# Transposing the gathered rows of a mixture-of-experts layer by DMA

## What was changed

SyncE transposes each tile of gathered rows with one DMA from SBUF to SBUF. XG has three buffers where it had four, XGT three where it had two (the third in the place of the fourth XG). A transfer of columns for tile a+3 is issued behind the store of tile a's results, in SyncE's order. The next gather into an XG buffer waits until the transfer that reads it has landed. TensorE's transposes and VectorE's copies are gone.

```diff
     EX = place("EX", [128, 1024], BF16, AT0 + 24576)
     WO0 = top[0]
     WO = place("WO", [128, 8192], BF16)
-    XGT = [place(f"XGT{i}", [128, 1024], BF16, WO0 + 8192 + 2048 * i) for i in range(2)]
     YB = [place(f"YB{i}", [128, 1024], BF16, WO0 + 12288 + 2048 * i) for i in range(2)]
     RT0 = top[0]
     RT = place("RT", [128, 4096], BF16)
@@ -337,7 +336,9 @@
     TB = place("TB", [128, 4096], BF16, LR0)
     RG = place("RG", [128, 2048], F32, EGM0)
     GI = place("GI", [128, 2048], I32, EGM0)
-    XG = [place(f"XG{i}", [128, 1024], BF16, EGM0 + 2048 * i) for i in range(4)]
+    XG = [place(f"XG{i}", [128, 1024], BF16, EGM0 + 2048 * i) for i in range(3)]
+    XGT = [place(f"XGT{i}", [128, 1024], BF16, at)
+           for i, at in enumerate((WO0 + 8192, WO0 + 8192 + 2048, EGM0 + 6144))]
     ZA = [place(f"ZA{i}", [128, 1024], F32, at) for i, at in enumerate((WO0, WO0 + 4096, LR0))]
     YP = [place(f"YP{i}", [128, 1024], BF16, at) for i, at in enumerate((KGZ0, KGZ0 + 2048, RT0, RT0 + 2048))]
     MM = place("MM", [128, 144], BF16)
@@ -414,9 +415,8 @@
     s_eid = sem("tile_expert_ready")
     s_ew = [sem(f"expert_landed{i}") for i in range(8)]
     s_eb = [sem(f"expert_converted{i}") for i in range(6)]
-    s_rg = [sem(f"rows_gathered{i}") for i in range(4)]
-    s_xgt = sem("rows_transposed")
-    s_xgc = sem("row_columns_ready")
+    s_rg = [sem(f"rows_gathered{i}") for i in range(3)]
+    s_xgc = [sem(f"row_columns_landed{i}") for i in range(3)]
     s_y = sem("expert_psum_full")
     s_yr = sem("expert_psum_read")
     s_yd = [sem(f"expert_rows_stored{i}") for i in range(2)]
@@ -540,12 +540,20 @@
         converted_load(6)
 
         e.wait_ge(s_ix, 1)
-        for i in range(4):
-            e.wait_ge(s_rg[i], 16)
+
+        def row_columns(a):
+            e.wait_ge(s_rg[a % 3], 16 * (a // 3 + 1))
+            e.dma_start_transpose(XGT[a % 3][:].rearrange("p (c r) -> p c r", r=128), XG[a % 3][:]
+                                  ).then_inc(s_xgc[a % 3], 16)
+
+        for a in range(3):
+            row_columns(a)
         converted_load(7)
         for a in range(NS):
             e.wait_ge(s_yr, a + 1)
             e.dma_start(y_d[128 * a:128 * (a + 1), :], YB[a % 2][:]).then_inc(s_yd[a % 2], 16)
+            if a + 3 < NS:
+                row_columns(a + 3)
 
         for t in range(last_beside, NT):
             e.wait_ge(s_o, t + 1)
@@ -637,11 +645,11 @@
                allow_small_or_imprecise_dtypes=True).then_inc(s_tab, 1)
 
         def gather_rows(a):
-            if a >= 4:
-                e.wait_ge(s_xgt, a - 3)
-            e.indirect_dma_start(XG[a % 4][:], None, x1_d[:, :],
+            if a >= 3:
+                e.wait_ge(s_xgc[a % 3], 16 * (a // 3))
+            e.indirect_dma_start(XG[a % 3][:], None, x1_d[:, :],
                                  IndirectOffsetOnAxis(ap=RI[:, R_ID + a:R_ID + a + 1], axis=0)
-                                 ).then_inc(s_rg[a % 4], 16)
+                                 ).then_inc(s_rg[a % 3], 16)
 
         def gather_results(t):
 
@@ -1013,30 +1021,18 @@
         e.wait_ge(s_ec, 1)
         e.matmul(rk[0:1, 384:384 + NS], EC[:, 0:1], ident[:, 0:NS], start=True, stop=True).then_inc(s_er, 1)
 
-        def gathered_transposes(a):
-            e.wait_ge(s_rg[a % 4], 16 * (a // 4 + 1))
-            if a >= 2:
-                e.wait_ge(s_xgc, a - 1)
-            for ci in range(NC):
-                i = e.transpose(mp_t[a % 2][:, 128 * ci:128 * (ci + 1)],
-                                XG[a % 4][:, 128 * ci:128 * (ci + 1)], ident)
-            i.then_inc(s_xgt, 1)
-
-        gathered_transposes(0)
         e.wait_ge(s_eid, 1)
         for a in range(NS):
-            if a + 1 < NS:
-                gathered_transposes(a + 1)
             if a < 8:
                 e.wait_ge(s_ew[a], 16)
             v = e.value_load(RI[0:1, R_EI + a:R_EI + a + 1], min_val=0, max_val=7 * EWS)
-            e.wait_ge(s_xgc, a + 1)
+            e.wait_ge(s_xgc[a % 3], 16 * (a // 3 + 1))
             if a >= 2:
                 e.wait_ge(s_yr, a - 1)
             for ci in range(NC):
                 for half in range(2):
                     i = e.matmul(mp[a % 2][:, 512 * half:512 * (half + 1)],
-                                 XGT[a % 2][:, 128 * ci:128 * (ci + 1)],
+                                 XGT[a % 3][:, 128 * ci:128 * (ci + 1)],
                                  EW[:, DynSlice(v + (1024 * ci + 512 * half), 512)],
                                  start=(ci == 0), stop=(ci == NC - 1))
             i.then_inc(s_y, 1)
@@ -1634,12 +1630,6 @@
         step(e.tensor_scalar(RF[:, R_W2:R_W2 + 16], RF[:, R_W1:R_W1 + 16], -1.0, 1.0, ALU.mult, ALU.add))
         e.wait_ge(s_v, cv.n)
 
-        def columns2(a):
-            e.wait_ge(s_xgt, a + 1)
-            if a >= 2:
-                e.wait_ge(s_y, a - 1)
-            e.tensor_copy(XGT[a % 2][:], mp_t[a % 2][:]).then_inc(s_xgc, 1)
-
         def first_choice(t):
             e.wait_ge(s_yg[t], 32)
             if t >= 3:
@@ -1660,10 +1650,7 @@
             e.tensor_scalar(RF[:, st:st + 1], RF[:, st + ST_MEAN:st + ST_MEAN + 1], -1.0, None,
                             ALU.mult).then_inc(s_vr, 1)
 
-        columns2(0)
         for a in range(NS):
-            if a + 1 < NS:
-                columns2(a + 1)
             if a in SUM_AT:
                 first_choice(SUM_AT[a])
                 second_choice(SUM_AT[a])
```

## The program it belongs to

```python
x = _layernorm(x + attention(x))
logits = xf @ gate_w.T
w, sel = jax.lax.top_k(logits, 2)
w = softmax(w)
expert_out = einsum('nc,edc->ned', xf, expert_w)
out = einsum('ne,ned->nd', w_full, expert_out)   # w_full: w at the two chosen experts
x = _layernorm(x + out)
```

## Baseline

| | before |
|---|---|
| median of 3 runs | 537.38 us |
| the profiled execution, its own time | 536.79 us |
| its span on the slowest core | 534.9 us |
| PE busy | 469.1 us, 88% |
| DVE busy | 327.3 us, 61% |
| ACT busy | 277.7 us, 52% |
| POOL busy | 272.1 us, 51% |
| DMA | 91.62 MB, mean 171 GB/s |
| chain of waits, PE's share | 78% of the span, 24% in the experts' matmuls (L1038) |

### One profiled run, no edit

How to read it: one execution, slowest core, us unless ns; L and a number is a source line. 1 busy time by engine, 2 the same in 40 slices (tenths; PEclk the granted TensorE clock), 3 DMA queues, 4 the chain that set the end, 5 groups by cost and what they waited for, 6 DMA issues and landing times.

```text
span 534.9 us, 10097 instructions; the slowest of 8 cores (531.7 to 534.9 us)
## 1 busy us (share of the span) xinstructions
PE 469.1 (88%) x3741; PEld 230.4 (43%) x3741; DVE 327.3 (61%) x663; ACT 277.7 (52%) x391; POOL 272.1 (51%) x298
## 2 busy tenths in 40 slices
PE   0899989999999999999999995259999999999920
PEld 0656743343444443444433343235555555555510
DVE  8387966654777676667655568821111766766774
ACT  0135259897766676767888814002222454554453
POOL 8203026667775776766778890042234545544330
PEclk9999999999999999999999998559999999999975
DMA  8999935989796759257692189948447699898673
GB/s 134 182 185 192 178 97 79 119 89 124 121 127 134 127 112 168 90 98 98 180 180 98 59 279 306 308 131 277 136 129 210 191 279 267 255 279 279 216 221 118
DMA packets 23591, 91.62 MB, mean 171 GB/s; under 512 B 3376, under 2 KB 3764, under 8 KB 22008
## 3 DMA queue, kind: packets, MB, share of 16 engines
q0 software_dynamic: 8848, 44.87, 47.1%
q1 hardware_dynamic: 12968, 39.81, 22.5%
q10 hardware_dynamic: 1728, 6.29, 3.9%
HBM read 94.38 MB, written 35.39 MB: 243 GB/s over the span
## 4 chain that ended last, share of the span: by engine, by line
PE 78%; DVE 7%; DMA 6%; ACT 5%; issue 2%; POOL 1%; POOLq 0%
PE mp L1038 24%; PE wb L733 11%; PE wb L808 8%; PE sp L759 8%; PE pv L773 8%; PE pv L776 5%; DMA XB<-xfm 3%; ACT ES L1059 3%; PE mp_t L1021 3%; PE pv L789 2%; PE wb L797 1%; PE mp L946 1%; PE wb L696 1%; PE wt L817 1%; PE wb L709 1%
## 5 line engine op out<-in xcount | busy, mean ns | idle before, releaser
L615 POOL TENSOR_TENSOR ES<-ES,CB 128x256 bf16<-128x256 bf16 (+1 forms) x160 | 137.3, 875 | 117.5 <-ACT ES L1059 117.2
L1059 ACT ACTIVATE ES<-sp 128x1024 bf16<-128x1024 f32 (+2 forms) x160 | 142.8, 960 | 46.3 <-PE sp L759 46.3
L1038 PE MATMUL mp<-EW,XGT 128*128 x624 | 142.6, 382 | 0.0
L1159 ACT CAST YB<-mp 128x1024 bf16<-128x1024 f32 x39 | 39.5, 1012 | 111.3 <-PE mp L1038 111.3
L1038 PEld LDWEIGHTS mp<-EW,XGT 128*128 128x128 bf16 x624 | 60.0, 99 | 66.1 <-issue 2.5
L642 POOL DMA_INDIRECT XG<-x1s,RI x39 | 37.0, 950 | 87.8 <-PE mp_t L1021 52.0
L1641 DVE COPY XGT<-mp_t 128x1024 bf16<-128x1024 bf16 x39 | 26.9, 691 | 78.1 <-PE mp_t L1021 78.1
L773 PE MATMUL pv<-ES,VB 128*64 128x512 bf16 (+2 forms) x448 | 68.8, 320 | 0.0
L776 PE MATMUL pv<-ES,CB 128*64 128x512 bf16 (+2 forms) x448 | 65.6, 307 | 0.0
L733 PE MATMUL wb<-XB,WQ 128*128 128x512 bf16 x256 | 59.9, 380 | 1.3 <-DVE VB L1283 1.3
L759 PE MATMUL sp<-QP,KB 64*128 64x512 bf16 (+2 forms) x448 | 54.6, 310 | 1.0 <-ACT ES L1059 0.3
(11 more groups left out here) (192 smaller groups left out, 593.1 us busy)
## 6 DMA issues: line engine op xcount, KB each, us to landing
ewb<-ewt POOLq DMA_DIRECT2D x6, 2048.0 KB, 20.4
EW<-ewb SPq DMA_DIRECT2D x6, 2048.0 KB, 17.0
ys<-YB SPq DMA_DIRECT2D x39, 256.0 KB, 4.3
XR<-xstd SPq DMA_DIRECT2D x16, 512.0 KB, 7.0
out<-ZA ACTq DMA_DIRECT2D x12, 512.0 KB, 5.1
XB<-xfm POOLq DMA_DIRECT2D x8, 512.0 KB, 23.4
x1s<-AT SPq DMA_DIRECT2D x16, 256.0 KB, 8.4
EW<-ewt POOLq DMA_DIRECT2D x2, 2048.0 KB, 16.1
```

Of the source, the lines that this page charges most:

```text
L615: e.tensor_tensor(v, v, m, ALU.mult).then_inc(s_mask, 1)
L1038: i = e.matmul(mp[a % 2][:, 512 * half:512 * (half + 1)], XGT[a % 2][:, 128 * ci:128 * (ci + 1)], EW[:, DynSlice(v + (1024 * ci + 512 * ha ...
L1059: e.activation(dst, src, AF.Exp, scale=0.125).then_inc(s_sr[n % 2], 1)
L1159: e.copy(YB[a % 2][:], mp[a % 2][:]).then_inc(s_yr, 1)
```

## Measured

Change in run time: +6.7%.

The kernel is slower: 574.24 us against 537.19 us (medians of four runs each), a ratio of 1.0665 with a 95% interval of 1.0623 to 1.0708. The profiled execution took 573.03 us, with a span of 570.9 us on its slowest core.

The account below looks back on a forecast made before the run. The prediction took the columns' transfer, in a loop of three tiles, to bound the experts' stage: (3.45 + 1.4 + 9 + 0.1) / 3 = 4.65 us a tile, 0.75 us more, 29 us over 39 tiles. It forecast 566 us, between 522 and 630.

Parts of the forecast that it names:

- The pace: Experts' stage: a tile takes 4.65 us, 0.75 us more than now, 29 us over 39 tiles.
- A transfer of 9 us: SyncE's transposing transfer of columns: estimated 9 us for a tile, where about 5.5 us would land in time.
- A loop of three tiles sets the pace: Experts' stage: matmuls 3.45, cast and handing over 1.4, transfer 9 and 0.1 us, over three tiles, give 4.65 us each.
- TensorE gets 17.6 us back: TensorE in the experts' stage: without transposes, 39 x 0.45 = 17.6 us would go if nothing else bound, giving 520 us.
- The strongest way to the other side: DMA engines: 256-byte pieces cost no more than 2 KB rows, transfer lands in 5.5 us, 522 us; faster by over 2%: 0.2.

## Review

### Why the prediction was right: right in direction and size, with two terms that missed and cancelled

**The main cause, as measured.** A DMA that transposes 256 KB from SBUF to SBUF holds packets under way for 1.88 us of all 16 DMA engines, and takes 5.8 and 6.4 us from issue to landing in the mean, on the two cores where all landings are recorded. It comes 39 times, in a stage where the DMA share was already 0.89 from 440 to 500 us, and it stands in one chain with the gather that fills the same buffer. TensorE waits 41.8 us for columns, and GpSimd 100.9 us for a buffer. With an ordinary copy of the same bytes in its place, under the same waits, the kernel took 546.33 us, and 28 of the 37 us were gone. Four kernels put the time in order; the first of them also has other waits, as a gather there waits for the matmuls:

| transfer of a tile | all 16 engines, us a tile | kernel us | ratio to before |
|---|---|---|---|
| none (rows multiplied as gathered) | 0 | 531.55 (one run) | 0.986 |
| ordinary copy, rows of 2 KB | 0.66 | 546.33 | 1.0141 (1.0114 to 1.0168) |
| ordinary copy, pieces of 256 bytes | 1.16 | 557.98 | 1.0368 (1.0331 to 1.0406) |
| transposing, pieces of 256 bytes | 1.88 | 574.24 | 1.0665 (1.0623 to 1.0708) |

The engines' time was read from the share of SyncE's queue in each profile, waiting included. Each microsecond of it in a tile goes with about 23 us of the kernel, (574.24 - 531.55) / 1.88, which is 0.58 us for each of the 39 tiles. And with as many bytes transposed beside the kernel before for 36 tiles, where TensorE needs none of them, the kernel took 582.77 us against 539.14. So the transfers cost time with no loop through them; there the stores, behind them in SyncE's queue, took 10.7 us to land and held up ScalarE, and through it TensorE.

**The pace.** The prediction said 4.65 us a tile for 3.90, 29 us in all, and 566 us. Measured were 4.75 us for 3.93 and 574.24 us, inside its range of 522 to 630.

**A transfer of 9 us.** The prediction estimated this from stores of 4.3 us, gathers of 5.1 us and the pieces of 256 bytes. The pieces are there, 1,024 a tile, but the term was too large. On the two cores where every landing is recorded the 39 transfers took 5.4 and 6.4 us in the median, 5.8 and 6.4 us in the mean; only 3 and 7 of them took 8.8 us or more. The transfers of 8.8 to 10.5 us in the chain of waits are the late ones, for which TensorE waited.

**A loop of three tiles sets the pace: (3.45 + 1.4 + T + 0.1) / 3, from the matmuls through cast, transfer and matmuls again.** This is the step that failed, though it gave nearly the right number. With the measured mean of 6.4 us for T it gives 3.78 us a tile, less than the 3.90 us of the kernel before, so by it the change would have lost nothing. The transfer was issued 2.4 and 3.0 us after the matmuls, in the mean of the two cores, where 1.4 us were counted, and landed columns waited 0.8 and 1.1 us more for TensorE. What the formula left out is the gather. In the change a gather waits until the transfer that reads its buffer has landed, and the next transfer from this buffer waits for the gathered rows. One turn of that loop, read from the times of issue and landing on the two cores, in the mean of 36 turns:

| part of a turn, us | core 4 | core 5 |
|---|---|---|
| transfer, issue to landing | 5.8 | 6.3 |
| until the gather is issued | 0.5 | 0.5 |
| gather, issue to landing | 5.9 | 6.5 |
| until the next transfer is issued | 0.9 | 1.1 |
| whole turn, for three tiles | 13.1 | 14.4 |
| for one tile | 4.37 | 4.79 |

Any closed turn adds up to the pace; what the table shows is how little of this one is slack. In 15 and 17 of the 36 turns the transfer was issued within 0.3 us of the landing of its rows. With the prediction's own figures, 9 us and 5.1 us, this loop is already 14.1 us, 4.7 us a tile, more than the loop that it counted. That the sum came out near is luck: a transfer taken some 3 us too long stood in for a gather that was left out, for columns that waited for TensorE, and for the clock.

A run in which the columns are issued ahead of the cast's end and the store took 572.45 us, a ratio of 1.0625 (1.0601 to 1.0649), the same as the change within the intervals. It issued them only 0.75 us earlier in the mean and not 1.3, since many then waited for their rows; by the prediction's loop even that would have bought some 10 us. The run does not show that the DMA engines are full, as the loop through the gather is untouched by it.

How the loss divides between the loop and the load stays open. The load is real, as the transfers beside the old kernel show, but in the change itself gathers and stores became only a little slower: 5.5 and 6.1 us for 5.1, and 6.1 and 5.6 us for 4.3, in the medians of the two cores.

**TensorE gets 17.6 us back.** With the transposes gone and no transfer in their place the kernel took 531.55 us in one execution, beside 539.14, 7.6 us less. With three buffers of XG held until the matmuls were done, PE began to wait for gathered rows at a pace of 3.72 us, 14.0 us in all. A busy share of 40 of 40 us says what bounds now, not how far the next bound is. With these buffers the term was too large by 10 us.

**Left out of the sum: the clock.** Once PE had holes, its granted clock fell to half, 1.2 of 2.4 GHz, for parts of the stage. From 440 to 500 us it was 0.94 in the mean where it had been 1.00, and the same 624 matmuls were busy 152.8 us for 142.6, 10.2 us more. In the prediction's sum it is 0.

**The strongest way to the other side** was that pieces cost no more than whole rows and that the transfer lands in 5.5 us, which would give 522 us. An ordinary copy of whole rows landed in 4.6 us in the median and the kernel still took 546.33 us. So even that condition, fulfilled, did not give a faster kernel. On core 3 of that run a turn of the loop through the gather was 12.3 us: 4.6 for the copy, 0.6, 5.8 for the gather and 1.3 until the next copy. How much of the 15 us over the kernel without a transfer is the load of the copy's bytes, and how much this loop, stays open; more buffers of XG were not tried.

**A rule that would give another time.** The Trainium skill, in "Advanced Engine Details and Errata", section "X-Bar Transpose (TRN2)", says that such transfers are "as fast as regular DMAs" and expects 350 to 400 GB/s. Here, beside other traffic, 256 KB in 1.88 us of all engines are 139 GB/s, and the ordinary copy at 0.66 us 397 GB/s; the measurement decides. By that rule the change would have cost what the ordinary copy did, 546 us, in place of 574.

### What to carry to other kernels

Before moving work from an engine to DMA, write down every loop that the new transfer closes, the one over the buffer that it reads as well as the one over its results. Here transfer and gather, 5.8 to 6.5 us each, came in series over three buffers and made a pace of 4.37 to 4.79 us a tile, while the loop through the matmuls alone would have kept 3.8. Price the transfer in time of the DMA engines too, and read the DMA share of the very stretch that it joins. Take the typical landing from all transfers and not from the chain of waits, which shows the late ones: 8.8 to 10.5 us there, 5.4 and 6.4 in the median. Price the saving by leaving the work out altogether in one run: here 17.6 us of TensorE's time were worth 7.6 us. And where an edit that should help changes nothing, look in its trace at whether it did what was meant, before a theory is given up.

### What the runs showed of the hardware

- The transposing transfer moves the same 1,024 pieces of 256 bytes a tile as a copy in pieces, and its median piece takes the same 18 ns in the trace's packets. But its mean is 30.3 ns against 18.4 (all cores): 3.2% of its pieces take over 50 ns, up to 3.3 us, and hold 40% of its time, where in the copy 0.05% do. So the transposing costs more by pieces that stall now and then, and not by a slower median piece. What they wait for was not found.
- A piece of 256 bytes takes 18 ns and a row of 2 KB 84 ns (medians), so in pieces a row costs 144 ns, 1.7 times as much.
- SyncE took 1.2 to 3.2 us to issue one transposing transfer of 256 KB, 1.4 us in the median, and 0.32 us for most of the ordinary stores of 256 KB.
- The DMA share went above 1 (1.09 from 440 to 500 us) while the bytes moved fell to 256 GB/s, where the same stretch with an ordinary copy showed 0.89 and 292 GB/s. The share is time in which packets are under way, waiting included; it has to be read beside GB/s. With the transfers beside the kernel before, TensorE stayed busy without a hole at shares of 1.02 and 1.08.
